# Output rows, norms and a quantised network as one stage over quads of 512 tokens

## The diff under test

Output_rows, the network with its norms, and own_rows become one block, middle. A list of steps (MiddleSteps) gives every engine the same order: VT, XT and ZT turn a quad's attention result, network input and next input into split columns; RW makes two blocks of output rows; ST and AP are statistics and apply of norm 0 to 3; G is gate and up of one chunk of 128 inner columns for one quad, M the split of the gated product, D the down product, YE the scaled result of a quad, C the choice of own rows. The loop is over quads outside and chunks inside, with rows and norms of the next and the previous quad placed between the chunks.

The weights come from memory turned already; during the narrow attention twelve parts of 512 columns are loaded and GpSimd subtracts 128 and splits them into tiles that stay in SBUF. The scales are applied behind the matmuls: the gate's in the activation, the up's in the gated product, the down's in YE. GpSimd, not VectorE, subtracts the low parts of the gated products, and GpSimd makes scale and offset of each norm, with a power of -0.5 in place of ScalarE's root and VectorE's reciprocal. The masks of the own attention move from the start of the kernel into this stage. Small tiles of the attention now lie inside other tiles.

```diff
-            dve.wait_ge(c_row, 16)
-            dve.wait_ge(c_key, 1)
-            for s in range(3):
-                dve.tensor_scalar(sh.mask_own[:, s, :], key, row[:, s:s + 1], MASKED, ALU.is_gt, ALU.mult)
...
+                    if step in ffn.loads:
+                        n = ffn.loads[step]
+                        if n:
+                            sp.wait_ge(s_raw, 16 * n)
+                        if n >= ffn.SLOTS:
+                            sp.wait_ge(s_prep, 3 * (n - ffn.SLOTS + 1))
+                        ffn.load(sp, n).then_inc(s_raw, 16)
...
+                    if step in ffn.turns:
+                        n = ffn.turns[step]
+                        if n % 3:
+                            pool.wait_ge(s_prep, n)
+                        else:
+                            pool.wait_ge(s_raw, 16 * (n // 3 + 1))
+                        ffn.prepare(pool, n // 3, n % 3).then_inc(s_prep, 1)
...
+        turns = [("PV", NQ * p + qi, jj) for p in range(1, PAIRS - 1) for qi in (2, 3) for jj in range(qi - 2, qi + 1)]
+        self.turns = {step: n for n, step in enumerate(turns)}
+        loads = [("PV", NQ - 1, jj) for jj in range(2)] + turns[1::3][:parts - 2]
+        self.loads = {step: n for n, step in enumerate(loads)}
...
+    def load(self, sp, n):
+        which, cols = self.part(n)
+        return sp.dma_start(self.staging[:, n % self.SLOTS, :].bitcast(I32), self.sources[which][:, cols])
+    def prepare(self, pool, n, turn):
+        which, cols = self.part(n)
+        raw = self.staging[:, n % self.SLOTS, :]
+        high, low = self.flat[which + "H"][:, cols], self.flat[which + "L"][:, cols]
+        if turn == 0:
+            return pool.tensor_scalar(raw, raw.bitcast(I32), -ZERO_POINT, 1.0, ALU.add, ALU.mult)
+        if turn == 1:
+            return pool.tensor_copy(high, raw)
+        return pool.tensor_tensor(low, raw, high, ALU.subtract)
...
+    def __init__(self):
+        halves = (range(0, 2), range(2, 4))
+        whole = (range(0, 4),)
+        norm = lambda kind, q, r, parts: [(kind, q, r, b.start, b.stop) for b in parts]
+        turn = lambda kind, q: [(kind, q, c) for c in range(C)]
+        rows = lambda q: [("RW", q, n) for n in range(2)]
+        steps = turn("VT", 0) + rows(0)
+        steps += norm("ST", 0, 0, halves) + norm("AP", 0, 0, halves) + turn("VT", 1)
+        steps += norm("ST", 0, 1, halves) + norm("AP", 0, 1, halves) + turn("XT", 0)
+        for q in range(NQ):
+            aside = [[] for _ in range(NCH)]
+            if q + 1 < NQ:
+                aside[0] += rows(q + 1)
+                aside[1] += norm("ST", q + 1, 0, whole)
+                aside[2] += norm("AP", q + 1, 0, whole)
+                aside[3] += norm("ST", q + 1, 1, whole)
+                aside[4] += norm("AP", q + 1, 1, whole)
+                aside[5] += turn("XT", q + 1)
+            if q + 2 < NQ:
+                aside[7] += turn("VT", q + 2)
+            if q:
+                aside[4] += norm("ST", q - 1, 2, whole)
+                aside[5] += norm("AP", q - 1, 2, whole)
+                aside[6] += norm("ST", q - 1, 3, whole)
+                aside[7] += norm("AP", q - 1, 3, whole)
+            if q >= 2:
+                aside[2] += turn("ZT", q - 2)
+            for ch in range(NCH):
+                n = q * NCH + ch
+                if q and ch == 2:
+                    steps += [("YE", q - 1, h) for h in range(2)]
+                steps.append(("G", n))
+                if n:
+                    steps.append(("M", n - 1))
+                steps += aside[ch]
+                if n >= 2:
+                    steps.append(("D", n - 2))
+        last, q = NQ * NCH - 1, NQ - 1
+        steps += [("M", last), ("D", last - 1), ("D", last)] + turn("ZT", q - 1)
+        steps += [("C", b) for b in range(q * BQ)]
+        for h in range(2):
+            steps += [("YE", q, h), ("ST", q, 2, 2 * h, 2 * h + 2)]
+        steps += norm("AP", q, 2, halves) + norm("ST", q, 3, halves) + norm("AP", q, 3, halves) + turn("ZT", q)
+        steps += [("C", b) for b in range(q * BQ, NB)]
+        self.steps, self.at, self.count = steps, {}, {}
...
+        with nc.Block() as block:
+            @block.sync
+            def _(sp):
+                sp.dma_start(sh.X[:, 0:BQ, :], x[:, 0:BQ, :]).then_inc(x_load[0], 16)
+                sp.dma_start(chosen[:], own_blocks).then_inc(s_chosen, 16)
+                sp.dma_start(row[:], own_row).then_inc(s_chosen, 16)
+                sp.dma_start(scale[:], scales).then_inc(s_scale, 16)
+                sp.dma_start(scaleD[:], down_scale.partition_broadcast(P)).then_inc(s_scale, 16)
+                for q in range(1, NQ):
+                    sp.dma_start(sh.X[:, q * BQ:(q + 1) * BQ, :], x[:, q * BQ:(q + 1) * BQ, :]).then_inc(x_load[q], 16)
+            @block.gpsimd
+            def _(pool):
+                pool.memset(power[:], -0.5)
+                pool.iota(key, pattern=[[1, TQ]], base=0, channel_multiplier=0).then_inc(s_key, 1)
+                pool.wait_ge(s_chosen, 32)
+                pool.tensor_tensor(pick[:], sh.ident[:].unsqueeze(1).broadcast_to([P, NB, P]),
+                                   chosen[:].unsqueeze(2).broadcast_to([P, NB, P]), ALU.mult).then_inc(s_pick, 1)
+                for step in plan.steps:
+                    if step[0] == "ST":
+                        _, q, r, a, b = step
+                        mine = slice(q * BQ + a, q * BQ + b)
+                        n = plan.at["ST", step]
+                        pool.wait_ge(s_var, n + 1)
+                        pool.tensor_scalar(wide[:, mine], mv[:, r, mine, 1], EPS, 1.0, ALU.add, ALU.mult)\
+                            .then_inc(s_root, 1)
+                        pool.tensor_scalar(minus[:, mine], mv[:, r, mine, 0], -1.0, 0.0, ALU.mult, ALU.add)\
+                            .then_inc(s_root, 1)
+                        pool.wait_ge(s_root, 3 * n + 2)
+                        pool.tensor_tensor(rstd[:, r, mine], wide[:, mine], power[:, 0:b - a], ALU.pow)\
+                            .then_inc(s_root, 1)
+                        pool.wait_ge(s_root, 3 * n + 3)
+                        pool.tensor_tensor(off[:, r, mine], minus[:, mine], rstd[:, r, mine], ALU.mult)\
+                            .then_inc(s_scaled, 1)
+                    if step[0] == "M":
+                        n = step[1]
+                        pool.wait_ge(s_mh, n + 1)
+                        pool.tensor_tensor(mL[:, n % MIDS, :], mid[:, n % 2, :], mH[:, n % MIDS, :], ALU.subtract)\
+                            .then_inc(s_ml, 1)
+                    if ("add", step) in plan.at:
+                        _, q, r, a, b = step
+                        if r == 0:
+                            pool.wait_ge(x_load[q], 16)
+                        pool.wait_ge(s_app, plan.at["AP", step] + 1)
+                        mine = slice(q * BQ + a, q * BQ + b)
+                        pool.tensor_tensor(sh.X[:, mine, :], sh.X[:, mine, :], sh.N[:, mine, :], ALU.add)\
+                            .then_inc(s_added, 1)
...
+                    elif kind == "G":
+                        n = step[1]
+                        q, ch = divmod(n, NCH)
+                        if ch == 0:
+                            pe.wait_ge(s_low, plan.at["turn", ("XT", q, C - 1)] + 1)
+                        inner = slice(ch * P, (ch + 1) * P)
+                        if n >= AHEAD:
+                            pe.wait_ge(s_mid, n - AHEAD + 1)
+                        for i in range(2):
+                            passes = [x for c in range(C) for x in split_passes(
+                                ffn.guH[:, c, i, inner], ffn.guL[:, c, i, inner], sh.xH[:, c, cols(q)],
+                                sh.xL[:, c, cols(q)])]
+                            for k, (w, y) in enumerate(passes):
+                                m = pe.matmul(AB[:, n % 2, i, :], w, y, start=(k == 0), stop=(k == len(passes) - 1))
+                            m.then_inc(s_ab, 1)
+                    elif kind == "D":
+                        n = step[1]
+                        q, ch = divmod(n, NCH)
+                        pe.wait_ge(s_ml, n + 1)
+                        if ch == 0 and q:
+                            pe.wait_ge(s_y, 2 * q)
+                        for b in range(BQ):
+                            qs = slice(b * P, (b + 1) * P)
+                            passes = split_passes(mH[:, n % MIDS, qs], mL[:, n % MIDS, qs], ffn.dH[:, ch, :],
+                                                  ffn.dL[:, ch, :])
+                            for k, (w, y) in enumerate(passes):
+                                m = pe.matmul(DN[:, b // 2, b % 2 * D:(b % 2 + 1) * D], w, y,
+                                              start=(ch == 0 and k == 0 and b % 2 == 0),
+                                              stop=(ch == NCH - 1 and k == 2), skip_group_check=True)
+                        m.then_inc(s_dn, 1)
...
+                    elif kind == "C":
```

(228 more changed lines are left out.)

646 lines of the change are left out of this document (135 added, 511 removed).

## The program it belongs to

```python
x = x + layernorm(attn0(layernorm(x)))      # 16 heads of 16, causal, then w_out
x = x + layernorm(ffn0(layernorm(x)))       # the stage of this change
x = x + layernorm(attn1(layernorm(x)))      # 16 heads of 128, own rows only
x = x + layernorm(ffn1(layernorm(x)))       # 64 experts, own rows only

def ffn0(h):                                # x is [1, 2048, 256]
    Wg = (gate_w - 128) * gate_scale[:, None]     # int32 [1024, 256]
    Wu = (up_w - 128) * up_scale[:, None]
    Wd = (down_w - 128) * down_scale[:, None]     # int32 [256, 1024]
    return (silu(h @ Wg.T) * (h @ Wu.T)) @ Wd.T
```

## Where the time went without the edit

| what | measured |
|---|---|
| time, median of 3 | 1349.79 us (1343.41 to 1401.29) |
| profiled execution | 1346.11 us, its slowest core's span 1344.4 us |
| spans of the cores | 1329.8 to 1344.4 us, granted clock 0.915 to 0.928 |
| busy: TensorE, VectorE, ScalarE, GpSimd | 83%, 61%, 48%, 18% of the span |
| narrow attention, from 100 to 600 us | TensorE busy 451.7 us, VectorE 365.8, GpSimd 55.3 |

### One profiled run, no edit

The page is one execution under the profiler, slowest core; times in us unless marked ns, Lnnn a source line. Parts: engine busy times, 40 slices in busy tenths (PEclk is TensorE's granted clock), DMA queues, the critical chain, the costliest instruction groups (busy, mean ns, idle before and its releaser), DMA issues. The chain is left out here.

```text
span 1344.4 us, 21240 instructions; the slowest of 8 cores (1329.8 to 1344.4 us)
## 1 busy us (share of the span) xinstructions
PE 1114.6 (83%) x7584; PEld 797.8 (59%) x7584; DVE 820.2 (61%) x1825; ACT 650.8 (48%) x1062; POOL 246.4 (18%) x279
## 2 busy tenths in 40 slices
PE   2926989999999999984699993589999999984886
PEld 2823434344444444434588873478888888874775
DVE  4335687778788787816555557455555555543786
ACT  3401465566666666674522236234435444344444
POOL 2010010101011110102100003242221321201664
PEclk9955698799999999997699996789999999996999
DMA  3891003033030312003110100210111101004840
GB/s 94 201 121 24 1 2 49 9 41 45 6 48 2 49 22 29 2 1 86 24 25 16 25 0 1 55 32 1 32 32 33 32 1 32 17 1 145 228 148 9
DMA packets 38419, 57.93 MB, mean 43 GB/s; under 512 B 9963, under 2 KB 30253, under 8 KB 35885
## 3 DMA queue, kind: packets, MB, share of 16 engines
q1 hardware_dynamic: 38317, 56.57, 19.9%
HBM read 47.57 MB, written 8.72 MB: 42 GB/s over the span
## 5 line engine op out<-in xcount | busy, mean ns | idle before, releaser
L1277 DVE TENSOR_REDUCE n_pieces<-n_M 128x1 f32<-128x512 f32 (+3 forms) x640 | 348.0, 602 | 66.1 <-PE n_M L1166 59.0
L1166 PE MATMUL n_M<-keys,queries 48*128 48x512 f32 (+2 forms) x640 | 246.3, 465 | 59.3 <-DVE n_pieces L1277 26.8
L1191 PE MATMUL n_S<-queries,keys 50*128 50x512 f32 (+2 forms) x640 | 235.2, 452 | 13.7 <-DMA queries<-n_rows 11.5
L1166 PEld LDWEIGHTS n_M<-keys,queries 48*128 48x128 f32 x640 | 117.4, 200 | 202.8 <-DVE n_pieces L1277 142.8
L1247 ACT ACTIVATE N<-n_S 128x1024 f32<-128x1024 f32 (+3 forms) x160 | 141.2, 898 | 76.3 <-PE n_S L1191 74.3
L1247 ACT ACTIVATE X<-n_S 128x1024 f32<-128x1024 f32 (+3 forms) x160 | 140.4, 900 | 77.9 <-PE n_S L1191 76.0
L1191 PEld LDWEIGHTS n_S<-queries,keys 50*128 50x128 f32 x640 | 108.2, 193 | 26.5 <-DMA queries<-n_rows 12.3
L1561 PE MATMUL w_O<-w_rowsH,w_ptH 128*128 128x256 f32 x320 | 96.2, 301 | 3.6 <-DVE w_ptL L1744 2.8
L1637 ACT CAST w_ptH<-w_TR 128x512 fp32r<-128x512 f32 x80 | 46.8, 585 | 103.9 <-PE w_TR L1544 103.9
L1561 PE MATMUL w_O<-w_rowsH,w_ptL 128*128 128x256 f32 x320 | 90.2, 282 | 0.0
L1491 PE MATMUL w_S<-xH,w_reach 128*128 128x512 f32 x256 | 89.0, 399 | 1.4 <-DVE w_reach L1696 1.4
(11 more groups left out here) (283 smaller groups left out, 2578.1 us busy)
## 6 DMA issues: line engine op xcount, KB each, us to landing
split_qk<-f_stage SPq DMA_DIRECT2D x32, 256.0 KB, 5.9
e_wS<-in_expert_weights SPq DMA_DIRECT2D x4, 1920.0 KB, 23.8
keys<-split_qk SPq DMA_DIRECT2D x48, 128.0 KB, 6.7
queries<-split_qk SPq DMA_DIRECT2D x48, 128.0 KB, 7.7
X<-in_L_attn_x SPq DMA_DIRECT2D x8, 512.0 KB, 8.0
e_wS<-in_expert_weights SPq DMA_DIRECT2D x2, 1536.0 KB, 13.8
e_gate<-gates SPq DMA_DIRECT2D x4, 704.0 KB, 21.6
queries<-n_rows SPq DMA_DIRECT2D x128, 2.0 KB
```

Source lines behind the costliest of these rows:

```text
L1166: m = pe.matmul(out[:, 0:max(width, 2 * P)], ops.side(queries, h)[:, p % 2, i * P:(i + 1) * P], ops.side(keys, h)[:, p % 2, c * TQ:c * TQ ...
L1191: m = pe.matmul(S[:, n % 2, h, at:TQ], ops.side(keys, h, 2)[:, p % 2, j * P:(j + 1) * P], ops.side(queries, h, 2)[:, p % 2, qi * TQ + at:( ...
L1277: dve.tensor_reduce(pieces[:, k % 2, h, i % BQ, c:c + 1], src[:, 0:width], AX.X, ALU.max)\
```

## Forecast, written ahead of the run

No single owner bounds the run; TensorE limits the network inside the rewritten 248 us stage. With 24 us head, 20 us tail and 6 us stalls exposed, 248 - 198 = 50 us come off, giving 1,300 us, range 1,282 to 1,324.

## Timing with the edit

The kernel now needs 3.5% less time.

The kernel takes 1297.41 us (median of 4 runs, 1296.75 to 1300.77) against 1346.6 us before (median of 4). The ratio is 0.965, with a 95% interval of 0.961 to 0.969: faster by 3.5%. One of the four runs before, at 1401.29 us, fell into a slower state of the chip and does not count in the ratio. The profiled execution took 1296.98 us; its slowest core is now core 1.

What follows compares the result with a forecast made beforehand.

Steps and rivals of the forecast that it cites:

- main step: In the rewritten stage, norms of three quads run under the network of another, within 50 us off the stage.
- Exposed head and end: Around the network: about 24 us stay exposed ahead of it against 55, and about 20 behind it against 45.
- the clocks of 0.54 and 0.73 around the network: TensorE does 11 of 39 us at clock 0.54 in the norms before, 21 of 45 at 0.73 behind.
- Stalls and work inside the network: TensorE's work in the new stage was put near 170 us in all, with 6 us of stalls added inside.
- The network by itself: TensorE's work for the network without weight turns was put at some 140 us.
- the sum's 198 us: Forecast length of the stage from last attention write to own columns, against 248 us before: 50 us off.
- Low parts on GpSimd: Gated products in the network: 1.29 us each instead of 0.68 on VectorE, hidden by near 4 us of slack.
- Weights prepared in the attention: Twelve weight parts prepared on GpSimd in the attention, some 30 us of work, charged at 3 us.
- The rival: In-order queues hold TensorE about 2 us on each of 32 steps, attention loses 10 us: near 1,375 us; slower 0.04.
- the masks that left the start: Masks moved away from the kernel's start: 1.5 us taken back there.

## Afterwards

### Why the prediction was right, and where its terms were off

The prediction was 1,300 us with a range of 1,282 to 1,324; the kernel takes 1297.41 us, 3.5% less than before (0.961 to 0.969). Its main step was that rows and norms of three quads disappear under the network of another. That is the main cause of the gain. With the change's weights, engines and instructions kept, but every quad's rows and norms taken out from under the network, the rewritten stage took 240.1 us in place of 198.7 and the kernel 1337.69 us, only 0.6% faster than before. The kernel before needed 248.4 us for the same stage. So 41.4 of the 49.7 us by which the stage became shorter come from the overlap, and 8.3 from everything else. The split holds for the better of two orders that were run without the overlap (the other took 253.2 us). In its head TensorE waits 9.6 us in front of the rows for low parts of turned columns, against 1.5 us in the change's head, so that by estimate a still better order could take some 8 us from the overlap's share; none was run.

- **Exposed head and end: near.** The prediction said that about 24 us stay exposed ahead of the network and 20 behind. On the slowest core of the change 26.3 us pass from the last attention write to the first gate matmul, and 19.5 from the last down product to the own columns. Against the kernel without overlap the head is 31.2 us shorter and the end 25.7, and the network grows by 15.4 us for the rows and turns that move into it: 31.2 + 25.7 - 15.4 = 41.5.
- **What the overlap gives is two things.** On core 0 TensorE runs the same matmuls with and without it, but is idle for 50.6 us without the overlap and for 20.6 with it: 30.0 us. The other 11.6 us are busy time, 190.2 against 178.6: the moved matmuls had run in stretches at a granted clock of 0.67 and 0.80 and now run in one at 1.00. A matmul of the rows' product took 402 ns in the mean in the head without the overlap and takes 282 ns under the network. The prediction named the clocks of 0.54 and 0.73 around the network, but counted no term for them. The Trainium skill, "TensorE: Matmul & The Clock Gate", section "Part 1: The HAM clock gate", says that the throttled clock is the default and that activity releases it; the trace agrees, with 1.00 where TensorE is busy for 126.20 of 126.20 us and 0.67 where it is busy for 37.11 of 62.60.
- **Stalls and work inside the network: both off, in opposite directions.** The prediction took about 170 us of TensorE work and 6 us of stalls. Measured were 178.0 us of busy time in the stage on the slowest core, and 1.2 us idle in the network's 154.2 (152.96 busy).
- **The network by itself: shorter than forecast.** The prediction put some 140 us on it without the weights' turns, and its sum left the network's stretch at the 148 us of before (248 less 55 and 45), plus the 6 us of stalls. From the first gate matmul to the last down product core 0 took 147.8 us before and takes 135.5 us without the overlap, all of it busy. With the overlap it takes 152.5 us: 15.8 for the moved rows and turns and 1.2 idle come on top. So the sum's 198 us for a stage that took 198.7 is in part luck: the stalls did not come, and the moved rows and turns, to which the sum gave no time in the network, took their place and that of the weights' turns.
- **Low parts on GpSimd: hidden but for the last two.** They cost 1.29 us there, as forecast. The slack, forecast as near 4 us, is 2.8 us in the median on the slowest core, from the end of a low part to its first down matmul, and 0.5 to 6.5 us for the first thirty of the 32; for the last two there is none, and TensorE's 1.2 us idle in the network are its wait for them. Put back on VectorE the low parts make the stage 2.8 us longer, which the kernel's time does not resolve (ratio 0.962 against 0.965, with intervals of 0.004 to 0.005 to either side).
- **Weights prepared in the attention: a cost that was not seen.** The prediction charged 3 us for some 30 us of GpSimd work. GpSimd's busy time there rose by 29.5 us (53.7 to 83.2 on core 0), and its clearing of masked halves still starts at most 0.15 us after its tile is written, as before. With the high and low parts written twice, 22.2 us more work, the attention ended at 591.7 us as with the work done once; but five executions with the same attention end it between 588.4 and 593.5, so the charge, by estimate 2.2 us for this work at 3 for 30, cannot be told from none by that end.
- **What ready weights give: not separated.** Between the first and the last gated product the network takes 126.2 us without the overlap, against 137.0 before, while the head and the end around it are 1.5 and 1.0 us longer than before. On core 0 TensorE's busy time in that stretch falls by 7.3 us (133.52 to 126.20) and its idle time by 3.5. The turns of the weights, in the trace of before 4.8 and 2.7 us of matmul time there, are of the size of the first; no run separated them from the missing sums into Y.
- **The rival did not happen.** The way to the other side was in-order queues that hold TensorE up by 2 us on each of 32 chunks, and an attention 10 us longer. The measured idle time of the network is 1.2 us in all, and the attention did not become longer.

The attention ends 1.7 us earlier on the mean core, and behind the stage, from the own columns to the end, the mean core takes 2.0 us more than before (496.5 against 494.5). Neither is more than scatter: executions whose code there is the same as in the change differ by 5.1 us in the attention's end and take 494.5 to 496.5 us behind the stage. So the 1.5 us counted for the masks that left the start stay unshown. The three make the mean span's 49.5 us: 1.7 + 49.7 - 2.0 = 49.4.

### What to carry to other kernels

Look for stages in which the busiest engine is idle on both sides of a stretch where it is saturated, and ask whether the work can be cut by tokens so that one piece's small work lies under another's big work; here that was worth five times as much as all else in the change together (41.4 against 8.3 us). The moved work cost 15.4 us in the saturated stretch, at the full clock, and freed 56.9 us outside it. To test such a claim, change the order of the steps alone, and compare stages rather than whole times; and look at the order of the control too, since a bad one here would have credited the overlap with 13 us too much.

### What the runs showed of the hardware that was not expected

The three masks of VectorE take 1.28 us at the start of the kernel before, and 4.63 us in the new stage, where GpSimd builds the choosing matrix at the same time. VectorE before, near the start of the span:

```profile
2.66 1.28 DVE L130 TENSOR_SCALAR mask_own<-Y,own_row 128x512 f32<-128x512 int32 x3 [0.34 <-DMA own_row<-in_own_row]
```

VectorE and GpSimd after, on core 1, and the three masks singly (least, median and most ns):

```profile
605.58 4.63 DVE L1100 TENSOR_SCALAR mask_own<-m_mid,m_row 128x512 f32<-128x512 int32 x3 [2.70 <-DMA m_row<-in_own_row]
...
605.63 3.90 POOL L925 TENSOR_TENSOR m_pick<-ident,m_chosen 128x2048 f32<-128x2048 f32 x1 [4.75 <-DMA m_row<-in_own_row]
...
L1100 DVE TENSOR_SCALAR mask_own<-m_mid,m_row x3: 477/486/3833, 605.6 to 609.7; 128x512 f32<-128x512 int32 x3
```

The first and the third mask take 0.49 and 0.48 us. The second takes 3.83: it starts at 605.98, while GpSimd's instruction runs, and ends at 609.82, 0.28 us after it. The Trainium skill, "SBUF — State Buffer", section "Who interferes with whom", says that VectorE and GpSimd share one pair of ports, that whoever has it keeps it for a whole instruction, and that `tensor_scalar` can be of the kind that asks for it; these rows agree, with the one mask that lasts as long as GpSimd's 3.90 us. It costs the head of the change 3.35 us of VectorE time (4.63 against 1.28); no run took it away, so what it costs the stage is open.

GpSimd's power of -0.5 takes 1.01 us on a tile of 128x4, against 0.19 to 0.20 us for the sums and products beside it. Here it lies on the norm's chain, for which TensorE waits in the head and the end but not in the network. Put back on VectorE, the subtraction of the low parts takes 0.73 us in the new stage, where GpSimd works beside it, against 0.68 us before, where GpSimd was idle; no run tested the cause.
